# Key sums of four heads on VectorE alone, norms in two steps, and three chunks projected in the opening of an attention and mixture-of-experts kernel

## The edit

1. `key_sum` of all four heads is added by VectorE, with one instruction of up to 2048 columns; GpSimd adds none, and ScalarE and TensorE wait for VectorE's count alone.
2. Of the 40 slots of a group 15 are direct instead of 18, and others than before; the last group has a set of its own, of 14. By the width of what they sum, slots on the diagonal being narrower, they come to 11 full slots (10.25 in the last group) instead of 13.25.
3. The norm of a chunk and its scaling with rotation are two steps in two slots (`NORMALISE_AT`, `ROTATE_AT`). Turned chunks are stored and stacked in separate steps (`TURN_AT`, `STACK_AT`).
4. In the opening the x tiles have buffers of their own and are all loaded without a wait; the weights come after the first tile. Twelve of the 16 tiles are transposed and chunks 0, 1 and 2 are projected there, each projection waiting only for its own tile; the last four tiles are transposed in slots 2, 3, 6 and 7 of group 0. Chunk 1 is turned in slots 0 and 1.
5. The zeros are written in 39 DMAs of 256 KB, 13 in each of groups 0 to 2.
6. The split of the output projection's weights on GpSimd is cut into five pieces at slots 23, 27, 28, 35 and 37 of the last group; it was one step at slot 26.

```diff
-PROJECT_AT = {(2, 0): 1, (2, 1): 2, (2, 2): 3, (2, 3): 4,
-              (3, 0): 7, (3, 1): 9, (3, 2): 10, (3, 3): 11,
+PROJECT_AT = {(2, 0): 1, (2, 1): 2, (2, 2): 3, (2, 3): 5,
+              (3, 0): 7, (3, 1): 8, (3, 2): 10, (3, 3): 11,
               (0, 0): 25, (0, 1): 26, (0, 2): 27, (0, 3): 28,
-              (1, 0): 32, (1, 1): 32, (1, 2): 34, (1, 3): 35}
-
-NORMALISE_AT = {(2, 0): 5, (2, 1): 6,
-                (3, 0): 11, (3, 1): 13,
-                (0, 0): 29, (0, 1): 30,
-                (1, 0): 36, (1, 1): 37}
-TURN_AT = {(2, 0): 8, (2, 1): 9,
-           (3, 0): 15, (3, 1): 16,
-           (0, 0): 31, (0, 1): 32,
-           (1, 0): 38, (1, 1): 39}
-LOAD_W_AT = 18
-SPLIT_W_AT = 22
-SPLIT_WO_AT = 26
-
-
-DIRECT = set(range(STEP_AT[1])) | {4, 5, 6, 10, 11, 14, 15, 23, 28, 29, 30, 36, 38, 39}
+              (1, 0): 32, (1, 1): 33, (1, 2): 34, (1, 3): 35}
+NORMALISE_AT = {(2, 0): 5, (3, 0): 10, (0, 0): 28, (1, 0): 38}
+ROTATE_AT = {(2, 0): 6, (3, 0): 13, (0, 0): 29, (1, 0): 39}
+TURN_AT = {(2, 0): 8, (2, 1): 13, (3, 0): 16, (3, 1): 23,
+           (0, 0): 34, (0, 1): 35, (1, 0): 0, (1, 1): 1}
+STACK_AT = {(2, 0): 9, (2, 1): 14, (3, 0): 21, (3, 1): 25,
+            (0, 0): 36, (0, 1): 36, (1, 0): 0, (1, 1): 2}
+LOAD_W_AT = 21
+SPLIT_W_AT = 23
+SPLIT_WO_AT = [23, 27, 28, 35, 37]
+
+DIRECT = set(range(STEP_AT[1])) | {4, 5, 10, 11, 12, 13, 22, 24, 36, 37, 38}
+DIRECT_LAST = set(range(STEP_AT[1])) | {4, 10, 11, 12, 13, 22, 24, 30, 35, 38}
 ADDING = [i for i in range(NC) if any(n not in DIRECT for n in range(STEP_AT[i], STEP_AT[i + 1]))]
 
-NORM_AFTER = 7
-
-FIRST_AFTER = 5
-
-
-def first_added(i):
-    return min(n for n in range(STEP_AT[i], STEP_AT[i + 1]) if n not in DIRECT)
+FIRST_TURN_AT = (0, 1)
+EARLY = 3 * TPC
+LATE_X_AT = {2: [12], 3: [13], 6: [14], 7: [15]}
+OPENING = [("x", 0), ("x", 1), ("p", 0), ("x", 2), ("x", 3), ("p", 1), ("x", 4), ("x", 5), ("x", 6), ("p", 2),
+           ("x", 7), ("p", 3), ("x", 8), ("p", 4), ("x", 9), ("p", 5), ("x", 10), ("p", 6), ("t", 0), ("p", 7),
+           ("x", 11), ("t", 1), ("p", 8), ("p", 9), ("p", 10), ("p", 11)]
+OPENING_LOW = [("x", 0), ("w", 0), ("x", 1), ("x", 2), ("x", 3), ("shift", 0), ("x", 4), ("x", 5), ("x", 6), ("x", 7),
+               ("norm", 0), ("rotate", 0), ("x", 8), ("x", 9), ("t", 0), ("x", 10), ("x", 11), ("t", 1), ("norm", 1), ("rotate", 1)]
+FILL_AT = [2, 5, 6, 10, 11, 12, 15, 19, 25, 26, 27, 28, 29]
...
-            for t in range(NT):
-                if t >= 4:
-                    sp.wait_ge(x_turned, t - 3)
-                sp.dma_start(x_in[:, t % 4, :], x_rows[t * P:(t + 1) * P, :]).then_inc(x_loaded[t % 4], 16)
-                if t == 3:
-                    load_w(sp, 0)
-                    sp.dma_start(tile_numbers[:], numbers.rearrange("(a h) -> a h", a=1).broadcast_to([P, MAX_TILES])).then_inc(numbers_loaded, 16)
-                    for to, of in ((cos, rope_cos), (sin, rope_sin)):
-                        for c in range(NC):
-                            sp.dma_start(to[:, c], of[c * CH:(c + 1) * CH, :].rearrange("(t p) f -> p t f", p=P)).then_inc(tables_loaded, 16)
-                    sp.dma_start(gain[:], q_gain.rearrange("(a h) -> a h", a=1).broadcast_to([P, HEADS])).then_inc(tables_loaded, 16)
-
-            sp.wait_ge(zero_made, 1)
-            sp.dma_start(xs_dram.rearrange("(j p) d -> p j d", p=P), zeros[:].unsqueeze(1).broadcast_to([P, MAX_TILES, D])).then_inc(zero_filled, 16)
-            def stack(g, c, which):
-                C = NC * g + c
-                n = 2 * C + which
-                stacked, to = ((q_stacked, q_stack[:, c % 2]), (k_stacked, k_stack[:, :, c * CH:(c + 1) * CH]))[which]
-                parts = ((0, 0, 1), (0, 1, 0))[which]
+            sp.dma_start(x_early[:, 0], x_rows[0:P, :]).then_inc(x_loaded[0], 16)
+            load_w(sp, 0)
+            for t in range(1, NT):
+                sp.dma_start(x_tile_in(t), x_rows[t * P:(t + 1) * P, :]).then_inc(x_loaded[t], 16)
+            for to, of in ((cos, rope_cos), (sin, rope_sin)):
+                sp.dma_start(to[:].rearrange("p c t f -> p (c t) f"), of.rearrange("(t p) f -> p t f", p=P)).then_inc(tables_loaded, 16)
+            sp.dma_start(gain[:], q_gain.rearrange("(a h) -> a h", a=1).broadcast_to([P, HEADS])).then_inc(tables_loaded, 16)
+            sp.dma_start(tile_numbers[:], numbers.rearrange("(a h) -> a h", a=1).broadcast_to([P, MAX_TILES])).then_inc(numbers_loaded, 16)
+
+            def fill_zeros(part):
+                rows = xs_dram[part * P:(part + 1) * P, :]
+                if part == 0:
+                    sp.wait_ge(zero_made, 1)
+                sp.dma_start(rows.rearrange("r d -> (r d)").rearrange("(p m n) -> p m n", p=P, n=P),
+                             zeros[:].unsqueeze(1).broadcast_to([P, D // P, P])).then_inc(zero_filled, 16)
+
+            def store_turned(g, c, which):
+                n = 2 * (NC * g + c) + which
                 sp.wait_ge(turn_high, n + 1)
                 sp.dma_start(turn_dram[c, which, 0], turned_h[:, which].bitcast(F32)).then_inc(turn_stored[which], 16)
                 sp.wait_ge(turn_low, n + 1)
                 sp.dma_start(turn_dram[c, which, 1], turned_l[:, which].bitcast(F32)).then_inc(turn_stored[which], 16)
+
+            def stack(g, c, which):
...
+                    if g < NG - 1 and slot in FILL_AT:
+                        sp.wait_ge(scores_ready, 2 * (SLOTS * g + slot))
+                        fill_zeros(len(FILL_AT) * g + FILL_AT.index(slot))
...
+            if not later(g):
+                nc.tensor.wait_ge(xT_high, TPC * c + tt + 1)
+                nc.tensor.wait_ge(xT_low, TPC * c + tt + 1)
...
             pe.wait_ge(consts_ready, 1)
-            for t in range(NT):
-                pe.wait_ge(x_loaded[t % 4], 16 * (t // 4 + 1))
-                if t >= 4:
-                    pe.wait_ge(xT_low, t - 3)
-                for k in range(KC):
-                    mm = nc.tensor.transpose(scores[:, (t % 4) // 2, t % 2, k * P:(k + 1) * P],
-                                             x_in[:, t % 4, k * P:(k + 1) * P], ident[:])
-                mm.then_inc(x_turned, 1)
-                if 0 <= t - FIRST_AFTER < TPC:
-
-                    pe.wait_ge(xT_low, TPC)
-                    pe.wait_ge(xT_high, TPC)
-                    pe.wait_ge(ident_ready, 1)
-                    pe_project(0, 0, t - FIRST_AFTER)
-            pe.wait_ge(xT_low, NT)
-            pe.wait_ge(xT_high, NT)
-            for which in range(2):
-                pe_turn(0, 0, which)
-            for tt in range(TPC):
-                pe_project(0, 1, tt)
+            for kind, n in OPENING:
+                if kind == "x":
+                    pe_turn_x(n)
+                elif kind == "p":
+                    pe_project(0, n // TPC, n % TPC)
+                else:
+                    pe_turn(0, n // 2, n % 2)
...
-            nc.tensor.wait_ge(sum_pool, added(g, STEP_AT[i + 1] - 1))
             for h in range(HG):
-                mm = nc.tensor.matmul(sums_ps[HD * h:HD * (h + 1), :], ones[:], key_sum[:, h, :], start=False, stop=False)
+                mm = nc.tensor.matmul(sums_ps[HD * h:HD * (h + 1), :], ones[:], key_sum[:, h, :],
+                                      start=False, stop=(STEP_AT[i + 1] - 1 not in direct_of(g)))
...
+                    if not later(g):
+                        for t in LATE_X_AT.get(slot, []):
+                            pe_turn_x(t)
...
+        def squares_of(g, c):
+
+            return (squares, squares_second, squares_third, squares)[c] if not later(g) else squares
...
-                    nc.scalar.wait_ge(sum_pool, before)
...
+        def dve_rotate(g, c):
+
+            C = NC * g + c
...
-                nc.vector.tensor_copy(key_sum[:, 0:3, :], probs[:, slot % 4, 0:3, :]).then_inc(sum_dve, 1)
+                nc.vector.tensor_copy(key_sum[:, :, :], probs[:, slot % 4, :, :]).then_inc(sum_dve, 1)
             else:
-                nc.vector.tensor_tensor(key_sum[:, 0:3, lo:CH], key_sum[:, 0:3, lo:CH], probs[:, slot % 4, 0:3, lo:CH],
+                nc.vector.tensor_tensor(key_sum[:, :, lo:CH], key_sum[:, :, lo:CH], probs[:, slot % 4, :, lo:CH],
...
+                    for gg, c, _ in work_at(ROTATE_AT, slot, g):
+                        dve_rotate(gg, c)
+                    if slot not in direct_of(g):
                         dve_add_keys(g, slot)
-                    for gg, c, stage in work_at(NORMALISE_AT, slot, g):
-                        if stage == 0:
-                            dve_norms(gg, c)
+                    for gg, c, _ in work_at(NORMALISE_AT, slot, g):
+                        dve_norms(gg, c)
...
-        def pool_split_wo(pool):
-            pool.wait_ge(wo_loaded, 32)
-            for which in range(2):
-                pool.wait_ge(turn_stored[which], 32 * NC * NG)
-            nc.gpsimd.tensor_tensor(wo_h[:], wo_raw[:], ones[:, 0:1].unsqueeze(2).broadcast_to([P, NG, D]), ALU.mult).then_inc(wo_high, 1)
```

(121 more changed lines are left out.)

82 lines of the change are left out of this document (50 added, 32 removed).

## What the kernel has to compute

```
q, k, v = (x @ w_qkv) per head           # x: [1, 2048, 512], heads 16 x 32
q, k    = unit_norm(q), unit_norm(k)
q, k    = rope(q, k) on even heads, unchanged on odd heads
logits  = q @ k^T * q_gain[head], causal
y       = softmax(logits) @ v
x       = layernorm(x + y @ w_out)
logits, top 2 of 8 experts by x @ gate_w, weights = their softmax shares
routed  = sum over the 2 experts of weight * (silu(x @ w_gate) * (x @ w_up)) @ w_down
shared  = (silu(x @ sw_gate) * (x @ sw_up)) @ sw_down
out     = layernorm(x + routed + shared)
```

## The kernel as it stood

| | |
|---|---|
| time, median of 3 runs | 1245.33 us (1244.3 to 1246.19) |
| profiled execution | 1241.09 us, its span 1239.3 us |
| TensorE matmul busy | 1120.2 us (90%) x6618 |
| VectorE busy | 611.9 us (49%) x1120 |
| ScalarE busy | 543.7 us (44%) x894 |
| GpSimd busy | 500.6 us (40%) x360 |
| chain that ended last | PE 65%, DVE 17%, issue 6%, POOL 4%, ACT 4%, DMA 3% |
| clock granted to TensorE | mean 0.96 of full speed |

### Its profile

One profiled execution on the slowest core, in us unless ns is written; L12 is line 12 of the kernel. 1 busy time (PEld: TensorE's weight loads), 2 busy tenths in 40 slices (PEclk: granted clock), 3 DMA queues, 4 the chain that ended last, 5 costly groups with the idle time before them and its releaser, 6 DMA issues.

```text
span 1239.3 us, 19831 instructions
## 1 busy us (share of the span) xinstructions
PE 1120.2 (90%) x6618; PEld 797.0 (64%) x6619; DVE 611.9 (49%) x1120; ACT 543.7 (44%) x894; POOL 500.6 (40%) x360
## 2 busy tenths in 40 slices
PE   5559899998998989999888999988999999999994
PEld 5436355653555535565336887767999999997763
DVE  2424676368760587636754755432222222222774
ACT  2226676566754676666763541112232323221131
POOL 1002364125540265403583303755446464612530
PEclk8769999999998999999989999999999999999997
DMA  5952323334033340333604500754344444312441
GB/s 145 367 150 69 102 61 85 94 94 119 10 87 95 94 119 15 94 89 95 196 1 147 161 23 35 262 222 121 93 143 151 145 147 147 128 52 77 115 158 68
DMA packets 90621, 141.73 MB, mean 114 GB/s; under 512 B 12272, under 2 KB 36848, under 8 KB 90544
## 3 DMA queue, kind: packets, MB, share of 16 engines
q1 hardware_dynamic: 74320, 103.48, 27.7%
q10 hardware_dynamic: 10944, 19.93, 4.7%
q0 software_dynamic: 5280, 17.31, 4.3%
HBM read 84.59 MB, written 56.10 MB: 114 GB/s over the span
## 4 chain that ended last, share of the span: by engine, by line
PE 65%; DVE 17%; issue 6%; POOL 4%; ACT 4%; DMA 3%; SPq 1%; ACTq 0%; DVEq 0%; POOLq 0%
PE scores L497 13%; PE bank L1134 10%; PE scores L1166 7%; PE bank L490 7%; PE scores L554 6%; PE bank L585 5%; PE bank L1191 5%; PE scores L414 3%; PE bank L1188 3%; POOL key_sum L1493 3%; ACT probs L1292 2%; DVE x L861 2%; DVE key_sum L1407 2%; PE scores L512 1%; DMA turn_scratch<-turned_l 1%
## 5 line engine op out<-in xcount | busy, mean ns | idle before, releaser
L1292 ACT ACTIVATE probs<-scores,shift_now 128x1024 f32<-128x1024 f32 (+3 forms) x320 | 298.8, 985 | 130.7 <-PE scores L1166 63.0
L1166 PE MATMUL scores<-q_stack,k_stack 96*128 96x512 f32 (+3 forms) x640 | 204.9, 424 | 22.1 <-DMA k_stack<-turn_scratch 13.5
L1166 PEld LDWEIGHTS scores<-q_stack,k_stack 96*128 96x128 f32 x640 | 115.2, 197 | 154.0 <-ACT probs L1292 74.3
L1493 POOL TENSOR_TENSOR key_sum<-key_sum,probs 128x512 f32<-128x512 f32 (+2 forms) x76 | 154.5, 2032 | 128.3 <-ACT probs L1292 124.6
L1407 DVE TENSOR_TENSOR key_sum<-key_sum,probs 128x1536 f32<-128x1536 f32 (+2 forms) x76 | 156.7, 2062 | 43.4 <-ACT probs L1292 41.5
L1191 PE MATMUL bank<-probs,v_sb 128*32 128x512 f32 (+3 forms) x1280 | 151.4, 545 | 0.0
L497 PE MATMUL scores<-ffn_w,xt_h 128*128 x624 | 131.9, 334 | 4.5 <-issue 4.4
L964 POOL TENSOR_TENSOR ffn_w<-raw,ones 128x1408 fp32r<-128x1408 f32 (+2 forms) x36 | 71.6, 2001 | 153.2 <-PE bank L490 102.7
L497 PEld LDWEIGHTS scores<-ffn_w,xt_h 128*128 128x128 f32 x624 | 103.5, 191 | 13.0 <-issue 10.9
L554 PE MATMUL scores<-x1T_h,ffn_w 128*128 128x512 f32 (+1 forms) x384 | 101.1, 399 | 2.0 <-DVE silu L806 2.0
L968 POOL TENSOR_TENSOR ffn_w<-raw,ffn_w 128x1408 fp32r<-128x1408 f32 (+2 forms) x36 | 91.0, 2539 | 2.1
(11 more groups left out here) (207 smaller groups left out, 1834.4 us busy)
## 6 DMA issues: line engine op xcount, KB each, us to landing
q_stack<-turn_scratch SPq DMA_DIRECT2D x48, 256.0 KB, 3.9
k_stack<-turn_scratch SPq DMA_DIRECT2D x48, 256.0 KB, 3.9
x_sorted<-zeros SPq DMA_DIRECT2D x1, 9984.0 KB, 28.9
y_sorted<-y_tile ACTq DMA_DIRECT2D x39, 256.0 KB, 2.1
x_tile<-x_sorted ACTq DMA_DIRECT2D x37, 256.0 KB, 2.7
turn_scratch<-turned_h SPq DMA_DIRECT2D x32, 256.0 KB, 2.7
turn_scratch<-turned_l SPq DMA_DIRECT2D x32, 256.0 KB, 3.3
raw<-w_gate SPq DMA_DIRECT2D x8, 704.0 KB, 5.2
```

The lines of the kernel that those rows point to most:

```text
L1166: mm = nc.tensor.matmul(scores[:, p, hh, lo:CH], k_stack[0:3 * HD, h, j * P:(j + 1) * P], q_stack[0:3 * HD, i % 2, h, lo:CH], start=True, ...
L1292: nc.scalar.activation(probs[:, slot % 4, 2 * p:2 * p + 2, lo:CH], scores[:, p, :, lo:CH], ACT.Exp, bias=shift_now[:, p:p + 1]).then_inc(e ...
L1493: nc.gpsimd.tensor_tensor(key_sum[:, 3, lo:CH], key_sum[:, 3, lo:CH], new, ALU.add).then_inc(sum_pool, 1)
```

## A guess before measuring

TensorE was taken to bound the kernel once attention runs, after waiting in the opening. The terms 18 + 6 - 3 + 11 + 4 - 5 gave 31 us less, 1214 us, between 1201 and 1232.

## Timing with the edit

The edit saved 6.5% of the run time.

The changed kernel takes 1163.51 us (median of 9 runs, 1160.45 to 1169.08), and the kernel before 1244.72 us on the same chip (median of 10). The ratio is 0.9352, with a 95% interval of 0.9333 to 0.9372: 6.5% less, about 81 us. The profiled execution took 1168.5 us, its span 1166.3 us.

The account below looks back on a forecast made before the run.

Parts of the forecast that it names:

- all adds on VectorE: In the groups: last-group waits of exp for GpSimd's adds mostly go, 4 us less; VectorE's wider adds cost about 5 us.
- chunk 2 projected in it: Opening: chunk 2's four projections leave the slots, 9 us; 16 transposes of x tiles enter, some 3 us; 6 us less.
- Direct sums: In each group: 13.25 full widths shrink to 11 (10.25 in the last), at 1.19 us each; 11 us less.
- The opening: Before the first scores: twelve projections from about 13 us end near 57 us, where scores started at 75.26; 18 us less.
- The wait for chunk 1 at slot 4: Group 0: chunk 1 is turned late, in slots 0 and 1, so a wait at slot 4 gives back 3 us.
- the zeros held up chunk 0: Opening: 10 MB of zeros stood in the queue of the turned chunk's transfers, one wait for turn_scratch alone 9.22 us.
- bursts of adds: Slots 14 to 21 and 25 to 35: adds of 2048 columns at about 2.35 us cost about 5 us in all.
- The rival of the forecast: Added slots: VectorE's adds at 3.2 us set the pace and eat the whole gain, for 1250 us; chance of slower 0.05.
- the last group, where the forecast counted 4 us: Last group: the waits of exp for GpSimd's adds, 5.1 us, mostly go; 4 us less.

## Review

### Why the prediction was wrong: right in direction, with well under half of the gain

The forecast was 1214 us, 31 us less; the change brought 81 us. The step of the forecast that failed most is that it gave the moves of norm, rotation and turn no price: with the direct sums they brought 35 us where 11 were forecast. The main cause of the outcome is that TensorE, which sets the time, stopped standing still: before the end of the last slot it was idle 84 us in the kernel before (76.9 less 36.23 us in the opening, 43.2 in the groups) and 31 us in the changed one (12.5 and 18.1), and with the gaps went the stretches at the lower clock behind them. By runs that put parts back, the 81 us are these:

| part | forecast | measured | by |
|---|---|---|---|
| all adds on VectorE | -4 + 5 = +1 | -13 to -15 | that alone on the kernel before: 1231.4 us, ratio 0.9899 |
| opening, chunk 2 projected in it, spread zeros, output weights in pieces | -18 - 6 + 3 = -21 | -33 | those 1231.4 us, against 1198.3 us for the changed kernel with the order of a group and its direct slots as before |
| order of a group and its direct slots | -11 | -35 | those 1198.3 us, against the changed kernel's 1163.5 us |

**Direct sums: right.** The forecast was 11 us of matmul work less. They are busy 50.4 us in the changed kernel (472 matmuls) and were busy 63.2 us in 576: 12.8 us less.

**The order of a group: the step that failed most, left out of the sum.** The prediction gave the moves of norm, rotation and turn the price zero. It read that TensorE was busy 150.91 of 160 us and took the remaining 9 us as given. In a group of the kernel before TensorE waited 6.4 us for VectorE at the transposes of rotated q and k and 1.5 us for the last add on GpSimd; now that is nothing. VectorE's chain from the sum of squares to the last rotation takes 7.8 us (9.6 us in group 1 of the kernel before, beside GpSimd's work), and adds stand in VectorE's queue between it and the low half of a turned tile; so a transpose in the next slots comes too early. The changed tables turn k of chunk 3 seven slots after q (16 and 23) instead of one, and chunk 0 at 34 and 35 instead of 31 and 32. With the direct sums' 12.8 us taken off, 22 us of the 35 are left for this. (The profiles of these two kernels are only 27 us apart; they show 12.9 us less busy and 14.9 us less idle time in the groups.) How strongly time hangs on these places was seen when the old norms and turns were put back with the new direct slots: 1229.8 us, with a gap of 7.1 to 7.4 us at one transpose in each of groups 0 to 2, and one of 4.7 to 4.9 us in all four groups at a direct sum that waited for VectorE behind a norm and rotation. Places and direct slots are one design; neither was timed without the other in a good order, so the split of 12.8 and 22 us between them rests on busy time, not on a run.

**The clock: missing from the sum.** The prediction priced every gap at its own length. The trace records the granted clock at either 1.2 or 2.4 GHz, and up to the last exponential it was 1.2 GHz for 71.7 us before and for 13.7 us after. In the kernel before it was at the lower level for 20.5 us from 65.1 us on, when TensorE had been standing since 61.7 us for the stacked chunk, and again for 10.2 us from 375.7 us, where the gap of 3.5 us at the end of group 1 lies. That price is not fixed: at the same place the changed kernel stood for 3.7 us, and the clock was lower for 3.4 us. The price is seen with the old turns put back: the 913 matmuls of group 1 took 138.14 us at a mean clock of 0.95, and 133.68 us at 1.00, so 12.7 us more of gaps in that group came with 4.5 us of slower work. The Trainium skill, "TensorE: Matmul & The Clock Gate" (Part 1: The HAM clock gate), has the array at 1.2 GHz after idleness and at 2.4 GHz when busy; the trace agrees, with the 20.5 us at the lower level that came with the 13.5 us of standing before the first scores.

**The opening: right mechanism, too small.** The forecast had scores start at 57 us; they started at 49.0 us, and the projections do set it, as forecast. The forecast allowed 3.56 us for each projection with the copies behind it; they came 3.09 us apart, x tiles included ((49.2 - 12.1) / 12), and the trace has transposes of x in the time of the copies; and the clock was 1.00 there, where it had been 0.77. By these two runs the opening is 25.7 us shorter (76.4 to 50.7 us), and group 0 7.5 us (148.2 to 140.7 us), as the projections of chunk 2 left it; that is the 33 us. The wait for chunk 1 at slot 4, priced at 3 us, was 1.9 us. That the zeros held up chunk 0 was right: written by one DMA in the opening again, with the new order kept, they make a part of its store 10.86 us long instead of 2.02, and the kernel 13 us slower.

**The adds: VectorE's side right, GpSimd's too small.** Forecast were 2.35 us for 2048 columns, and 5 us lost to bursts of adds; measured were 2.29 us, and the exponentials wait 1.3 us in all for VectorE. What the forecast missed is that GpSimd's adds cost VectorE time. With GpSimd beside it VectorE was busy 182.1 us with 89 adds of three heads, and 193.4 us with four heads where GpSimd added none. So the fourth head cost VectorE 11.3 us, and not a third more. The rival of the forecast, adds at 3.2 us that set the pace, did not come true: the long adds of the kernel before stood beside GpSimd's work, which the change took away. Of its 60 adds of 1536 columns 38 ran with GpSimd computing for over half of their time, with a median of 2.19 us, and 13 without it, at 1.75 us. And in the last group, where the forecast counted 4 us, GpSimd's adds stood in line with the split of the output weights: moving them alone took 7.7 us off that group, and 1.5 to 2.6 us off the others, of which the forecast had nothing.

**What stays open.** The three parts are taken in one order (adds, opening, order of a group); put back alone into the changed kernel GpSimd's adds cost 5.5 to 7 us, not 13 to 15, so the parts overlap by some 7 us. None of the moves of norm, rotation, turn and stack was run alone, nor was the output weights' split in pieces. Of the 33 us of the opening only the zeros' 13 us come from a run of their own; the earlier projections and their new order were not taken apart.

### What to carry to other kernels

- When one engine is over 90% busy, list its own waits before pricing a change: 6.4 us of waits at a few transposes in each group, with the clock that fell behind them, were here of the same order as the 12.8 us of matmul work that the change took away.
- A product must stand behind its whole chain on the other engine, that engine's queue included: here 7.8 us of norm and rotation plus the adds queued between them. Moving the consumer a few slots later cost nothing that the runs show; and where the other engine's load changes, its places have to be found anew.
- A bulk DMA that nothing needs soon belongs where no short transfer stands on the path: 10 MB of zeros in the opening made the kernel 13 us slower than the same zeros in 39 pieces over three groups, which took 410.6 us with them and 409.0 us without.

### What the runs showed of the hardware

- VectorE and GpSimd slow each other. In the kernel before VectorE's adds of 1536 columns took a median of 2.19 us when GpSimd was computing for over half of their time (38 adds) and 1.75 us when it was not (13 adds); in the changed kernel those of 2048 columns took 2.94 us (11 adds, beside other work of GpSimd) and 2.29 us (54 adds). The Trainium skill, "GPSIMD Engine Reference" (1. Specifications), says that GpSimd's access to SBUF is shared with VectorE and contended by VectorE instructions with two inputs there; the trace agrees, an add having two. GpSimd itself took a mean of 2.23 us for up to 512 columns in the run with its adds put back, longer than VectorE's 2.05 us for up to 1536.
- A store of 256 KB behind 10 MB in the same queue took 10.86 us from its issue to landing; in the changed kernel the same store took 2.02 us, and all such stores a median of 2.5 to 2.7 us.
